# One block for the first and the causal stage, with twelve score products and maxima ahead of the last selections

### Which function is being tuned?

```python
N_HEADS, HEAD_DIM = 16, 8
q = (x @ Wq.T).reshape(B, S, H, Dh)
k = (x @ Wk.T).reshape(B, S, H, Dh)
v = (x @ Wv.T).reshape(B, S, H, Dh)
q, k = _rope(q, k)
scores = jnp.einsum('bqhd,bkhd->bhqk', q, k) * scale
scores = jnp.where(causal, -jnp.inf, scores)
attn = jax.nn.softmax(scores, axis=-1)
out = jnp.einsum('bhqk,bkhd->bqhd', attn, v).reshape(B, S, H * Dh)
return out @ Wo.T
...
x = x + _L0_attn_ref(_layernorm(x, axis=-1), ...)
x = x + _L0_ffn_ref(_layernorm(x, axis=-1), ...)
```

### Which lines change?

Both stages stand in one block, so no engine waits for all others between them; semaphores that count the stacking copies, the low parts and the value copies guard what the barrier guarded. The first twelve of the sixteen units of the first chunk are made in the first stage. Eight stand ahead of the seventh selection, the other four among the last two selections, one after every second pair. They use the three banks that the projections leave free. VectorE takes the last low part ahead of stacking the seventh pass, not after it. The plan of the causal stage begins with these units as done.

```diff
+EARLY_UNITS, FIRST_UNITS, EARLY_BANKS = 12, 8, 3
...
         free = {b: (0.0, None) for b in range(BANKS)}
+        for n in range(EARLY_UNITS):
+            b = n % EARLY_BANKS
+            self.unit_bank.append(b)
+            self.unit_prior.append(free[b][1])
+            max_end.append(-4.0)
+            free[b] = (-4.0, (UNIT, n + 1))
...
+    def early_units(j):
+
+        n = j // 2 - PAIRS * (NB - 1)
+        rest = EARLY_UNITS - FIRST_UNITS
+        return range(FIRST_UNITS + rest * n // PAIRS, FIRST_UNITS + rest * (n + 1) // PAIRS) if n >= 0 else ()
...
         @block.vector
+            def take_early(n):
+                take_max(n)
+                if units[n + 1][1] != units[n][1]:
+                    row_max(n)
...
+                    for unit in early_units(j - 1) if j % 2 else ():
+                        take_early(unit)
...
             for n in range(2 * NB + LAG):
                 if n < 2 * NB:
                     products(n)
+                if n == 2 * NB:
+                    for unit in range(FIRST_UNITS):
+                        take_early(unit)
+                    take_middle(n - 1)
                 if 0 <= n - LAG < 2 * NB:
                     stack(n - LAG)
-                if 0 <= n - 1 < 2 * NB:
+                if 0 <= n - 1 < 2 * NB - 1:
                     take_middle(n - 1)
+
+            for n in range(EARLY_UNITS, len(units)):
+                take_max(n)
+                if n > EARLY_UNITS and units[n - 1][1] != units[n][1]:
+                    row_max(n - 1)
+            row_max(len(units) - 1)
...
         @block.scalar
+            act.wait_ge(s_low, 2 * NB)
+            for s, (k, kt) in enumerate(steps):
...
         @block.tensor
+                    for unit in early_units(j):
+                        max_scores(unit)
...
+                if n == 2 * NB:
+                    pe.wait_ge(s_const, 16 * 5)
+                    pe.wait_ge(s_byact, PAIRS)
+                    pe.wait_ge(s_bydve, PAIRS)
+                    pe.wait_ge(s_prod, 4 * NB)
+                    for unit in range(FIRST_UNITS):
+                        max_scores(unit)
                 if 0 <= n - LAG < 2 * NB:
                     select(n - LAG)
...
-    with nc.Block() as block:
-        @block.tensor
...
+            pe.wait_ge(s_byact, NB * PAIRS)
+            pe.wait_ge(s_bydve, NB * PAIRS)
+            pe.wait_ge(s_vc, NB)
+            pe.wait_ge(s_vset, 2)
             for s, (k, kt) in enumerate(steps):
```

More of the change, by code:

```diff
@@ L301, in stacked, with width, own, own_with_max @@
         return (s_byact if mine else s_bydve), sum(by_scalar(u) == mine for u in PICKED[:j + 1])
+    OB = 7
+    scale = float(DH) ** -0.5
+    s_sm = [sem(f"max_scores{par}") for par in range(2)]
+    s_smr = sem("max_taken")
+    s_mneg, s_two = sem("row_max"), sem("max_split_steps")
+    s_turn = sem("max_turned")
+    s_mrow = [sem(f"max_rows_in{i}") for i in range(2)]
+    s_st = [sem(f"scores{par}") for par in range(2)]
+    s_e, s_av, s_oc = sem("exps"), sem("values"), sem("out_copied")
+    plan = Plan()
+    units, steps = plan.units, plan.steps
+    def width(n):
+        k, t, pair, c, par = units[n]
+        return min(BLK, P * (t + 1) - BLK * c)
+    def own(par):
+        return slice(HALF * par, HALF * par + SPLIT)
+    def own_with_max(par):
+        return slice(HALF * par, HALF * par + SPLIT + 2)
+    def early_units(j):
+        n = j // 2 - PAIRS * (NB - 1)
+        rest = EARLY_UNITS - FIRST_UNITS
+        return range(FIRST_UNITS + rest * n // PAIRS, FIRST_UNITS + rest * (n + 1) // PAIRS) if n >= 0 else ()
     with nc.Block() as block:
@@ L322, in _ @@
                 sp.dma_start(dst[:, :, :], a[name]).then_inc(s_const, 16)
+            for k, (q, g) in enumerate(CHUNKS):
+                sp.wait_ge(s_e, plan.turn_slot[k] + 1)
+                for w in range(2):
+                    for par in range(2):
+                        at = HALF * par + SPLIT + w
+                        sp.dma_start(qs[at:at + 1, 2 * g:2 * g + 2, q, :],
+                                     mrow[4 * w + 2 * par:4 * w + 2 * par + 2, k % 2, :]).then_inc(s_mrow[k % 2], 16)
+            for k in (NC - 2, NC - 1):
+                sp.wait_ge(s_mrow[k % 2], 64 * (k // 2 + 1))
         @block.gpsimd
@@ L357, in _, with take_max, row_max @@
                 take_high(n)
+            for k in range(NC):
+                pool.wait_ge(s_mneg, TPB * (k + 1))
+                if k >= 1:
+                    pool.wait_ge(s_two, 3 * k)
+                pool.tensor_copy(mhigh[:, :, :], mneg[:, k, :, :]).then_inc(s_two, 1)
+                pool.wait_ge(s_two, 3 * k + 1)
+                if k >= 2:
+                    pool.wait_ge(s_turn, k - 1)
+                pool.tensor_copy(mtwo[:, k % 2, :, 0:4], mhigh[:, :, :]).then_inc(s_two, 1)
+                pool.wait_ge(s_two, 3 * k + 2)
+                pool.tensor_tensor(mtwo[:, k % 2, :, 4:8], mneg[:, k, :, :], mtwo[:, k % 2, :, 0:4],
+                                   ALU.subtract).then_inc(s_two, 1)
         @block.vector
         def _(dve):
+            def take_max(n):
+                k, t, pair, c, par = units[n]
+                row = TPB * k + t % TPB
+                if row >= 2 and (pair % 2, c, par) == (0, 0, 0):
+                    dve.wait_ge(s_mneg, row - 1)
+                dve.wait_ge(s_sm[par], n // 2 + 1)
+                dve.tensor_reduce(mpart[:, t % 2, 2 * par + pair % 2, c:c + 1], ps[:, plan.unit_bank[n], 0:width(n)],
+                                  X_AXIS, ALU.max).then_inc(s_smr, 1)
+            def row_max(n):
+                k, t, pair, c, par = units[n]
+                dve.wait_ge(s_smr, n + 1)
+                dve.tensor_reduce(mneg[:, k, t % TPB, :], mpart[:, t % 2, :, 0:t // TPB + 1], X_AXIS,
+                                  ALU.max, negate=True).then_inc(s_mneg, 1)
+            def take_early(n):
+                take_max(n)
+                if units[n + 1][1] != units[n][1]:
+                    row_max(n)
             def stats(g):
@@ L411, in _, with copy_max, exps, copy_out @@
                     products(n)
+                if n == 2 * NB:
+                    for unit in range(FIRST_UNITS):
+                        take_early(unit)
+                    take_middle(n - 1)
                 if 0 <= n - LAG < 2 * NB:
                     stack(n - LAG)
-                if 0 <= n - 1 < 2 * NB:
+                if 0 <= n - 1 < 2 * NB - 1:
                     take_middle(n - 1)
+            for n in range(EARLY_UNITS, len(units)):
[3 more added lines that the diff above has]
+            row_max(len(units) - 1)
         @block.scalar
         def _(act):
+            def copy_max(k):
+                act.wait_ge(s_turn, k + 1)
+                if k >= 2:
+                    act.wait_ge(s_mrow[k % 2], 64 * (k // 2))
+                act.activation(mrow[:, k % 2, :], ps[0:8, plan.slot_bank[plan.turn_slot[k]], :], ACT.Copy).then_inc(s_e, 1)
+            def exps(s, j):
+                k, kt = steps[s]
+                q, g = CHUNKS[k]
+                off = max(0, kt - TPB * q) * P
+                par = plan.par[s][j]
+                act.wait_ge(s_st[par], plan.scores_done[s][j])
+                if s >= DEPTH and j == 0:
+                    act.wait_ge(s_av, s - DEPTH + 1)
+                act.activation(probs[:, s % DEPTH, j // 2, par, 0:BLK - off], ps[:, plan.slot_bank[plan.score_slot[s][j]], 0:BLK - off],
+                               ACT.Exp, scale=scale).then_inc(s_e, 1)
+            def copy_out(k):
+                q, g = CHUNKS[k]
+                act.wait_ge(s_av, plan.steps_through[k])
+                act.activation(outT[:, g, q * BLK:(q + 1) * BLK], ps[:, OB, :], ACT.Copy).then_inc(s_oc, 1)
             def copy_turned(b):
@@ L531, in first_attention @@
[L531 to L548, removed]
@@ L550, in own @@
[L550 to L556, removed]
-    with nc.Block() as block:
+            act.wait_ge(s_low, 2 * NB)
+            for s, (k, kt) in enumerate(steps):
+                for j in range(4):
+                    for n in plan.units_before[s][j]:
+                        if n in plan.turn_after_unit:
+                            copy_max(plan.turn_after_unit[n])
+                    exps(s, j)
+                    if (s, j) in plan.copy_after_exps:
+                        copy_out(plan.copy_after_exps[s, j])
+                    if (s, j) in plan.turn_after_scores:
+                        copy_max(plan.turn_after_scores[s, j])
@@ L559, in _ @@
+            copy_out(NC - 1)
         @block.tensor
@@ L623, in turn_max, with turn, project_values @@
                 mm.then_inc(s_turn, 1)
-            pe.wait_ge(s_const, 16 * 5)
+            pe.wait_ge(s_w, 48)
+            def turn(b):
+                if b >= 1:
+                    pe.wait_ge(s_xtc, b)
+                for j in range(TPB):
+                    t = TPB * b + j
+                    pe.wait_ge(s_xn, t + 1)
```

(74 more changed lines are left out.)

### What does the profiler show before the change?

How to read it: one execution, slowest core, us unless ns; L and a number is a source line. 1 busy time by engine, 2 the same in 40 slices (tenths; PEclk the granted TensorE clock), 3 DMA queues, 4 the chain that set the end, 5 groups by cost and what they waited for, 6 DMA issues and landing times. The chain is left out here.

```text
span 867.0 us, 20142 instructions
## 1 busy us (share of the span) xinstructions
PE 791.0 (91%) x7712; PEld 425.5 (49%) x7712; DVE 656.2 (76%) x1310; ACT 588.8 (68%) x1324; POOL 328.3 (38%) x288
## 2 busy tenths in 40 slices
PE   5768899999999999999989779999999899999987
PEld 2324444443343333233327446766666466666754
DVE  5768989999999999999604667777655667787543
ACT  4662467777886888888994367767653577776641
POOL 4420000000000000000002899999654998898231
PEclk9985889999998999999999999999999999999999
DMA  6000000000000000000005111212220011111101
GB/s 197 1 1 2 2 2 3 2 3 2 1 2 1 2 2 2 1 3 2 2 1 213 56 38 33 45 35 45 56 96 1 13 42 39 42 39 40 31 20 37
DMA packets 26532, 24.96 MB, mean 29 GB/s; under 512 B 12443, under 2 KB 19909, under 8 KB 26181
## 3 DMA queue, kind: packets, MB, share of 16 engines
q1 hardware_dynamic: 26436, 23.67, 10.0%
HBM read 12.13 MB, written 1.05 MB: 15 GB/s over the span
## 5 line engine op out<-in xcount | busy, mean ns | idle before, releaser
L704 DVE TENSOR_REDUCE max_part<-ps 128x1 f32<-128x512 f32 (+3 forms) x640 | 342.2, 602 | 15.4 <-PE ps L581 7.0
L660 ACT ACTIVATE probs<-ps 128x512 f32<-128x512 f32 (+3 forms) x640 | 290.0, 557 | 68.8 <-PE ps L597 34.9
L581 PE MATMUL ps<-k_stack,q_stack 48*128 48x512 bf16 (+3 forms) x640 | 161.2, 366 | 4.4 <-DVE max_part L704 1.9
L597 PE MATMUL ps<-q_stack,k_stack 50*128 50x512 bf16 (+3 forms) x640 | 157.4, 360 | 5.2 <-DMA q_stack<-max_rows 4.4
L612 PE MATMUL ps<-probs,v_rows 128*32 128x512 f32 (+3 forms) x1280 | 152.6, 549 | 2.4 <-ACT early L666 1.2
L687 POOL CAST max_high<-max_neg 128x16 bf16<-128x16 f32 x16 | 3.2, 198 | 356.5 <-DVE max_neg L711 356.5
L1512 POOL TENSOR_TENSOR norms<-norms,minus_half 128x16 f32<-128x16 f32 x32 | 93.8, 2931 | 2.7
L581 PEld LDWEIGHTS ps<-k_stack,q_stack 48*128 48x128 bf16 x640 | 49.1, 96 | 86.9 <-DVE max_part L704 43.2
L597 PEld LDWEIGHTS ps<-q_stack,k_stack 50*128 50x128 bf16 x640 | 45.5, 94 | 85.8 <-ACT probs L660 48.1
L1588 DVE TENSOR_TENSOR early<-ps,xpos_tab 128x512 f32<-128x512 f32 x64 | 41.5, 687 | 54.3 <-PE ps L1159 49.2
L1504 POOL TENSOR_TENSOR early<-early 128x1024 f32<-128x1024 f32 x32 | 75.6, 2362 | 13.7 <-DVE early L1575 13.7
(11 more groups left out here) (123 smaller groups left out, 1312.2 us busy)
## 6 DMA issues: line engine op xcount, KB each, us to landing
v_shifted<-v_l SPq DMA_DIRECT2D x62, 130.0 KB, 2.3
early<-in_rope SPq DMA_DIRECT2D x4, 512.0 KB, 7.5
xpos_tab<-in_xpos SPq DMA_DIRECT2D x2, 1024.0 KB, 6.3
wqkv<-in_wqkv SPq DMA_DIRECT2D x2, 768.0 KB, 7.6
xpos_tab<-in_xpos SPq DMA_DIRECT2D x2, 768.0 KB, 9.7
x_rows<-in_x SPq DMA_DIRECT2D x4, 256.0 KB, 3.7
q_stack<-max_rows SPq DMA_DIRECT2D x64, 2.0 KB
early<-xa SPq DMA_DIRECT2D x32, 32.0 KB
```

Of the source, the lines that this page charges most:

```text
L581: mm = pe.matmul(dst, qs[own(par), pair, t // TPB, t % TPB * P:(t % TPB + 1) * P], ks[own(par), pair, c, 0:keys], start=True, stop=not diag)
L597: mm = pe.matmul(dst, ks[own_with_max(par), pair, kt // TPB, kt % TPB * P:(kt % TPB + 1) * P], qs[own_with_max(par), pair, q, off:BLK], st ...
L660: act.activation(probs[:, s % DEPTH, j // 2, par, 0:BLK - off], ps[:, plan.slot_bank[plan.score_slot[s][j]], 0:BLK - off], ACT.Exp, scale= ...
L704: dve.tensor_reduce(mpart[:, t % 2, 2 * par + pair % 2, c:c + 1], ps[:, plan.unit_bank[n], 0:width(n)], X_AXIS, ALU.max).then_inc(s_smr, 1)
```

### How fast was the old version?

| what | value |
| --- | --- |
| median of 3 runs | 869.82 us (868.48 to 872.29) |
| the profiled execution, its own time | 868.75 us |
| its span in the profile | 867.0 us |
| mean granted TensorE clock | 0.97 |
| PE busy | 791.0 us (91%) |
| DVE busy | 656.2 us (76%) |
| ACT busy | 588.8 us (68%) |
| POOL busy | 328.3 us (38%) |

### What happened to the run time?

Run time stayed within half a per cent, down by 0.37%.

| | before | after |
| --- | --- | --- |
| median of 13 runs each | 868.94 us (866.29 to 872.29) | 866.01 us (862.39 to 870.48) |
| median in a second comparison, another five rounds | 869.49 us | 865.44 us |
| span of the profiled execution | 867.0 us | 863.7 us |
| mean granted clock | 0.97 | 0.97 |

The ratio of the times is 0.9963 (95% interval 0.9946 to 0.9979), 2.9 us by the medians. In the second comparison it is 0.9953 (0.9937 to 0.9969), 4.1 us. The kernel became faster by 0.4 to 0.5%: inside the range of the forecast, whose 864.8 us it misses by 1.2 us in the first comparison.

What follows compares the result with a forecast made beforehand. The prediction took hand-offs to bound the kernel where the change acts: TensorE's waits in the first stage's tail, then VectorE's maxima. It summed 4.8 + 0.5 - 0.3 = 5.0 us gained, giving 864.8 us, range 860.0 to 868.8 us.

Steps and rivals of the forecast that it cites:

- a gain of 5.0 us: First stage's tail and causal stage's head: 4.8 us of maxima plus 0.5 for the block change, less 0.3 for delayed copies.
- A gain of over 0.5%: Whole kernel: faster by over 0.5% had a chance of 0.55; within 0.5% had 0.35, slower 0.10.
- the place and the kind of the gain: Twelve first maxima leave the causal stage's head, about 4.8 us, and mostly fit into waits in the first stage's tail.
- The forecast delay of the seventh selection: First stage's tail: eight products on three banks end near 60 us, so the seventh selection starts about 1.8 us later.
- the head: Start of the causal stage: twelve first maxima with row reductions fill VectorE from 69.00 to 73.78 us, about 4.8 us.
- the block change: Between first and causal stage: putting both in one block saves about 0.5 us.
- the delay of the last copies: End of the first stage: the moved work delays the last stacking copies by a net 0.3 us.
- the earlier low part: First stage's tail: last low part taken near 60.6 instead of 62.09 us, giving about 1.5 us back.
- The other side: Slower outcome, chance 0.10: the causal stage's new plan loses about 5 us more than is gained, 875 us.
- The strongest case against: Causal stage: TensorE waits longer for next chunks' rows, low clock ten more microseconds; 875 us; slower had chance 0.10.
- an earlier rise: TensorE's granted clock, 0.50 through 82 to 88 us although fully busy: rising earlier may add a little gain.

### Why was the prediction right, and where it was off by 2 us?

**Main cause.** The prediction was a gain of 5.0 us. The kernel became 2.9 to 4.1 us faster (ratios 0.9963, interval 0.9946 to 0.9979, and 0.9953, interval 0.9937 to 0.9969) because twelve score products and maxima, together with the earlier last low part, moved into waits at the end of the first stage. From the seventh pass's low part to the first product that turns a chunk's maxima it took 20.39 and 20.53 us in two traces before, and 17.30 and 17.50 us in two traces after. This distance is called the stretch below. The rest of the causal stage kept that lead: 383.67 us from there to its last output copy before, 383.77 us after. The order in which TensorE takes the remaining products is the same in both kernels, entry for entry; only the PSUM banks differ.

**The time was nearer than the gain, in part by luck.** The forecast of 864.8 us is 5.0 us less than the 869.8 us of the first three runs. Over thirteen runs the kernel before has a median of 868.94 us, from which the same gain gives 863.9 us. Of the 5.0 us the stretch shows 3.1. A gain of over 0.5%, which had the greater chance (0.55), did not come: it was 0.4% in the first comparison and just under 0.5% in the second.

**Right: the place and the kind of the gain.** The prediction took the maxima from the head of the causal stage and put them into waits of the tail. VectorE's busy time from 56 to 60 us went from 2.38 to 3.89 us, TensorE's from 1.58 to 3.04 us. The forecast delay of the seventh selection, 1.8 us, is what the trace has: it starts 0.73 us behind the seventh low part before and 2.52 us after.

**Mis-sized: the head, 4.2 us and not 4.8.** The prediction put the twelve maxima that leave the head of the causal stage at 4.8 us, from 69.00 us to the line that starts at 73.78 us, which it took for the thirteenth maximum. Lines of a timeline are groups, and this one begins with the fourteenth. The kernel before has ahead of it:

```profile
69.00 1.22 DVE L704 TENSOR_REDUCE max_part<-ps 128x1 f32<-128x128 f32 x5 [0.83 <-PE ps L565]
...
70.20 1.54 DVE L704 TENSOR_REDUCE max_part<-ps 128x1 f32<-128x256 f32 x4
...
71.73 2.08 DVE L704 TENSOR_REDUCE max_part<-ps 128x1 f32<-128x384 f32 x4
73.72 0.15 DVE L711 TENSOR_REDUCE max_neg<-max_part 128x4 f32<-128x4 f32 x1
```

Five, four and four are thirteen. The maxima of 512 columns in this kernel take 0.6 us or a little more, so the thirteenth starts near 73.2 us, and 69.0 to 73.2 is 4.2 us.

**Wrong: half a microsecond for the block change.** The prediction added 0.5 us because no engine waits for all others between the stages any more. But TensorE has to wait for the last stacking copies with or without the barrier. From the end of the last copy to the first maximum behind it were 0.83 us before and 1.01 us after. One block alone, with no early unit and the low part at its old place, took 868.83 us beside 868.65 us for the kernel before (ratio 1.0009, interval 0.9997 to 1.0020), and shortened the stretch by 0.2 to 0.4 us.

**Mis-sized: the delay of the last copies, 0.9 us and not 0.3.** The prediction let the moved work delay the last stacking copies by 0.3 us: the seventh selection 1.8 us later, of which the earlier low part gives 1.5 back. The seventh selection came 1.8 us later as forecast, but the earlier low part gave back 0.9 us and not 1.5. The low part lay ready at 59.8 us and the last selection began at 63.2 us: it no longer waited for VectorE but for TensorE itself, busy for 7.72 of the 8 us from 60 to 68 us at a granted clock of 0.50. The last copies end 11.75 us behind the seventh low part before and 12.66 us after. 4.2 less 0.9, and less the 0.2 us by which the first maximum follows them later, is 3.1 us, the measured gain of the stretch.

**What each part is worth alone.** The parts don't add up. With the early low part but no early unit the stretch took 20.01 us, for 20.4 to 20.5 before: VectorE waits for the middle part ahead of its copies, and TensorE then waits 1.84 us for the copies. With twelve units but the old place of the low part it took 18.91 and 19.02 us, as the last selection waits 1.25 us for the low part. With eight units and the early low part, 19.21 and 19.36 us. Only both together give 17.4 us: the units fill the time in which the low part's input is not ready, and the early low part keeps the last selection from waiting behind the units.

**The other side did not come.** The strongest case against was longer waits for the next chunks' rows and a longer low clock. The half-clock time near the head of the causal stage neither grew nor went; it only lies elsewhere. Windows of 72 to 76 us, before and then after:

```profile
72.00:76.00 4.00, 2.77 (x28) 1.61 (x25) 4.00 (x11) 0.00 (x0) 0.01 (x1) 0.93 0.01 4
72.00:76.00 4.00, 3.72 (x32) 2.03 (x32) 3.34 (x15) 0.59 (x1) 0.61 (x3) 0.50 0.00 0
```

Before, the granted clock was 1.00 from 72.4 to 75.8 us, while TensorE waited for VectorE's maxima anyway, and 0.50 on both sides of this, from 58.8 to 89.5 us: 27.3 us in all. After, it was 0.50 without a break from 58.8 to 86.0 us, 27.2 us. The prediction's hint that an earlier rise may add something gave nothing that the stretches show.

**What stays open.** The kernels with only a part of the change did not become faster in the whole, though their stretch is shorter. Twelve units with the old low part: ratio 1.0009 (0.9989 to 1.0028), 1.5 us gained in the tail and 1.1 to 1.5 us lost again in the causal stage in the two traces, which adds up to no gain. But part of the loss lay between the first and the sixth turning product in one trace (73.13 us, for 70.67 and 71.79 before) and behind them in the other (71.81 us), so two traces don't show that it belongs to this kernel. Eight units: ratio 1.0025 (1.0005 to 1.0046), 1.1 us gained in the tail, 0 to 0.9 us lost in the causal stage, which does not explain the sign. Early low part alone: ratio 1.0020 (0.9999 to 1.0040), also above what its stretch allows. The order of TensorE's remaining products is that of the kernel before in all three, so it is not the cause. The last two had a trace in which the untouched part of the first stage took 49.4 to 49.9 us for 47.8. Eight units had 47.8 in a second trace, so this is a draw; whether some kernels draw it more often, with eleven traces in all, can't be said. That the kernel with both parts gains in the whole what its stretch gains is therefore measured, in two comparisons; why these three don't is not shown.

### To carry to other kernels

Work put into the waits of another stage is worth what it saves less what it delays there; count that delay on the engine that is last once the waits are filled, at the clock it has there. Twelve units fitted and saved 3.1 us; sixteen made the same stretch 4.0 us longer than twelve did, because a unit behind every sixth selection product, and not every twelfth, split groups that had overlapped. When single executions spread by more than the effect, cut the trace at events that every version has, and take a second trace: the stretch that the change touches repeated within 0.2 us, where whole times of one kernel spread over 8 us.

### What did the runs show of the hardware?

**Half-clock stretches are drawn anew.** The kernel with eight early units ran its last four projections in 3.64 us in one execution (granted clock 0.57 from 49 to 53 us) and in 1.98 us in another. In one trace of the kernel with twelve units and the old low part, the second set of four projections took 3.78 us:

```profile
15.15 3.78 PE L693 MATMUL ps<-early,wqk 128*128 128x512 f32 x4 [0.53 <-DVE probs L467]
```

and in the other trace of the same kernel 1.98 us:

```profile
15.39 1.98 PE L693 MATMUL ps<-early,wqk 128*128 128x512 f32 x4 [0.81 <-DVE probs L467]
```

The profile's granted clock reads 1.00 from 15 to 19 us in both, so half clock is inferred here from the duration alone, which is near the 3.64 us of the hit above.

Each such hit costs 1.7 to 1.8 us, 0.2% of this kernel. It can also only move: with one block alone the last projections took 3.68 us, but the set at 25 us took 1.99 us, where the other traces have 2.8 to 3.7, and A was 47.59 us. The same happens late: in the second trace of the changed kernel a window has 0.72 where the first has 1.00, and the rest of that span is 1.8 us longer.

```profile
838.00:844.00 6.00, 5.65 (x24) 4.45 (x25) 1.61 (x3) 0.69 (x1) 5.79 (x5) 0.72 0.15 44
```

The Trainium skill, "TensorE: Matmul & The Clock Gate", section "What's actually happening", says that the number of slow matmuls at a kernel's start varies from run to run of the same kernel; the traces agree, as by their durations the first four projections are slow in every trace (3.57 to 3.78 us), and the next four too in three of eleven.

**Products on 32 rows overlap with their neighbours.** Twelve selection products for four pairs of heads took 1.76 to 2.12 us at half clock, six alone 1.46 us, with one product at 0.63 us. A unit between the two groups of six, one product on 48 rows and two mask products on 64, takes this overlap away: 2.92 us for the twelve and 0.6 us for the unit. The Trainium skill, "TensorEngine Tiling (Array Packing)", section "Key Properties", says that tiles work independently and can run matmuls in parallel, and that a change of the tiling mode drains TensorE; the overlap agrees with these numbers, and no run here separates a drain from a plain lack of a neighbour to overlap with.
